# Attention's input weights: split copies kept in DRAM, or raw weights split unit by unit on the chip

### Which function is being tuned?

```python
def _L0_attn_ref(X, ln_w, ln_b, W_in, W_out):
    B, S, D = X.shape                  # 4, 512, 512; 16 heads of 32
    ...
    Xn = (X - mu) * jax.lax.rsqrt(var + LN_EPS) * ln_w + ln_b
    qkv = jnp.einsum('bsd,df->bsf', Xn, W_in)
    Q, K, V = jnp.split(qkv, 3, axis=-1)
    ...
    Q, K = (_rope(Q), _rope(K))
    scores = jnp.einsum('bhqd,bhkd->bhqk', Q, K) / jnp.sqrt(jnp.float32(Dh))
    probs = jax.nn.softmax(scores, axis=-1)
    ctx = jnp.einsum('bhqk,bhkd->bhqd', probs, V)
    ctx = ctx.transpose(0, 2, 1, 3).reshape(B, S, D)
    out = jnp.einsum('bsd,df->bsf', ctx, W_out)
    return out + X

def _L0_ffn_ref(hidden_states, gate_w, bias, w_gate, w_up, w_down, ws_gate, ws_up, ws_down):
    # 64 experts, 6 for each token, inner size 192
    x = hidden_states.reshape(-1, H)
    router_logits = x @ gate_w
    topk_w, topk_ids = _grouped_topk(router_logits, bias)
    y = _routed_moe(x, topk_w, topk_ids, w_gate, w_up, w_down)
    shared = jax.nn.silu(x @ ws_gate) * (x @ ws_up) @ ws_down
    return (y + shared).reshape(orig_shape)

x = L0_attn_X                          # [4, 512, 512] f32
x = x + 0.5 * _L0_ffn_ref(_layernorm(x, axis=-1), ...)
x = x + _L0_attn_ref(_layernorm(x, axis=-1), L0_attn_ln_w, L0_attn_ln_b, L0_attn_W_in, L0_attn_W_out)
x = x + 0.5 * _L0_ffn_ref(_layernorm(x, axis=-1), ...)
return x
```

### Which lines change?

The stored copies of the split `W_in`, their store, and the casts (ScalarE) and subtractions (VectorE) that made them ahead of attention are taken out. The Q and K columns of a unit are loaded raw, 512 KB in place of 1 MB, into a buffer `qkr`, and split there: VectorE makes the high part at step 11 of a unit, GpSimd the low part at step 12, for the unit three further on. The first unit's Q and K columns and all of V's (1.5 MB) are loaded late in the first layer's experts and split by ScalarE and VectorE after the last expert. SyncE's queue changes its order: expert pair 0 is issued before the stores of the normalized tiles, pair 1 in their midst, pairs 2 and 3 after the input is copied out. One output buffer moves to another place.

```diff
--- before.py
+++ after.py
@@ -102,14 +102,11 @@
 
         s_x = [sem(f"s_x{g}") for g in range(4)]
         s_c, s_ln, s_fw, s_gw = sem("s_c"), sem("s_ln"), sem("s_fw"), sem("s_gw")
-        s_wqk = sem("s_wqk")
-        s_wd = sem("s_wd")
-        s_aw, s_rp, s_wo = sem("s_aw"), sem("s_rp"), sem("s_wo")
+        s_wqk, s_wv, s_rp, s_wo = sem("s_wqk"), sem("s_wv"), sem("s_rp"), sem("s_wo")
 
 
 
         ya_d, yb_d, yc_d = [nc.dram_tensor(n, [T, D], F32, kind="Internal").ap() for n in ("ya_d", "yb_d", "yc_d")]
-        wp_d = nc.dram_tensor("wp_d", [128, 2, 4, 3 * D], F32, kind="Internal").ap()
 
 
         AW = 156 * KB
@@ -160,9 +157,9 @@
         a_ST, a_exp, a_pv, a_dr, a_O, a_x2 = [sem("a_" + x) for x in ("ST", "exp", "pv", "dr", "O", "x2")]
 
 
-        wf = [at("wf", (66 + 12 * c) * KB, [128, 3 * D], F32R) for c in range(4)]
-        wh = [at("wh", (72 + 12 * c) * KB, [128, 3 * D], F32R) for c in range(4)]
-        s_wf = [sem(f"s_wf{c}") for c in range(4)]
+        qk0 = at("qk0", 35 * KB, [128, 4, 2, 128])
+        v0 = at("v0", 39 * KB, [128, 4, D])
+        qkr = at("qkr", AW + 4 * KB, [128, 4, 2, 128])
         w_hi, w_lo = sem("w_hi"), sem("w_lo")
 
 
@@ -213,7 +210,8 @@
                 o += 2 * 1152
                 assert o + 4 * 2048 <= A1 + 32 * KB
                 f.osb = [at("osb", o + j * 2048, [CAP, D]) for j in range(4)]
-                f.osb += [at("osb", A1 + 32 * KB + j * 2048, [CAP, D]) for j in range(NO - 4)]
+                f.osb += [at("osb", A1 + 32 * KB + j * 2048, [CAP, D]) for j in range(3)]
+                f.osb.append(at("osb", 164 * KB if n == 0 else A1 + 38 * KB, [CAP, D]))
                 f.R = [at(f"R{j}", A2 + 4 * KB * j, [128, NT, E]) for j in range(7)]
                 f.keyT = at("keyT", A2 + 32 * KB, [128, T // 2])
                 f.sgs = at("sgs", A2 + 36 * KB, [128, 2, S])
@@ -419,7 +417,7 @@
             if third == 0:
                 e.wait_ge(a_xT, i + 1)
                 if i == 0:
-                    e.wait_ge(s_aw, 32)
+                    e.wait_ge(w_lo, 2)
                 turn(e, ("V", i), a_V, i + 1)
             bk = bank(has["V", i])
             for n in range(4 * third, 4 * third + 4):
@@ -433,7 +431,7 @@
             if third == 0:
                 if k == 0:
                     e.wait_ge(a_xT, 4 * b + 4)
-                    e.wait_ge(s_wqk, 32 * u + 32)
+                    e.wait_ge(w_lo, u + 2 if u else 1)
                 turn(e, ("P", u, k), a_cos, 2 * u + k + 1)
             bk = bank(has["P", u, k])
             for n in range(4 * third, 4 * third + 4):
@@ -674,17 +672,19 @@
                 e.wait_ge(f_shc, 16 * f.n + i + 1)
                 e.dma_start(f.y[1][128 * i:128 * i + 128, :], f.XN[:, i % 4, :]).then_inc(s_ys[i % 4], 16)
 
-        def act_cast(e, c):
-            e.wait_ge(s_wf[c], 16)
-            e.copy(wh[c][:, :], wf[c][:, :].bitcast(F32)).then_inc(w_hi, 1)
+        def act_first_weights(e):
+
+            e.wait_ge(f_d, E)
+            e.wait_ge(s_wqk, 32)
+            e.copy(wqk[:, 0, :, :, :], qk0[:, :, :, :]).then_inc(w_hi, 1)
+            e.wait_ge(s_wv, 16)
+            e.copy(wv[0][:, :, :], v0[:, :, :]).then_inc(w_hi, 1)
 
         def act_route(e, f):
             SC, W = f.R[0][:, :, :], f.R[5][:, :, :]
             e.preload_act_table(ACT.Sigmoid)
             e.wait_ge(f_lg, f.n + 1)
             e.activation(SC.rearrange("p (a i) e -> p a (i e)", a=2), ps[2][:, :, :], ACT.Sigmoid).then_inc(f_sc, 1)
-            if not f.n:
-                act_cast(e, 3)
             act_shared_silu(e, f, 0)
             act_shared_silu(e, f, 1)
             act_shared_silu(e, f, 2)
@@ -822,10 +822,9 @@
                 act_root(e, f1, g)
                 for i in range(4 * g, 4 * g + 4):
                     act_tile(e, f1, i)
-                    if i in (5, 8, 10):
-                        act_cast(e, (5, 8, 10).index(i))
             act_route(e, f1)
             act_experts(e, f1)
+            act_first_weights(e)
             for r in range(2):
                 scattered(e, f1, E - 2 + r)
             act_attention(e)
@@ -892,9 +891,17 @@
             e.tensor_tensor(f.hTs[gq % 2][:, 0, :], f.sgs[:, 0, :], bank(bu), ALU.mult)
             e.tensor_tensor(f.hTs[gq % 2][0:64, 1, :], f.sgs[0:64, 1, :], bank(br)[64:128, :], ALU.mult).then_inc(f_hs, 1)
 
-        def dve_rest(e, c):
-            e.wait_ge(w_hi, c + 1)
-            e.tensor_tensor(wf[c][:, :], wf[c][:, :].bitcast(F32), wh[c][:, :].bitcast(F32), ALU.subtract).then_inc(w_lo, 1)
+        def dve_first_weights(e):
+
+            e.wait_ge(w_hi, 1)
+            e.tensor_tensor(wqk[:, 1, :, :, :], qk0[:, :, :, :], wqk[:, 0, :, :, :].bitcast(F32), ALU.subtract).then_inc(w_lo, 1)
+            e.wait_ge(w_hi, 2)
+            e.tensor_tensor(wv[1][:, :, :], v0[:, :, :], wv[0][:, :, :].bitcast(F32), ALU.subtract).then_inc(w_lo, 1)
+
+        def dve_weights(e, u):
+
+            e.wait_ge(s_wqk, 32 * u + 32)
+            e.tensor_copy(wqk[:, 0, :, :, :], qkr[:, :, :, :]).then_inc(w_hi, 1)
 
         def dve_route(e, f):
             SC, SB, P1, P2, SEL, W, P3 = [r[:, :, :] for r in f.R]
@@ -989,9 +996,6 @@
             e.wait_ge(f_step, 21 * f.n + R_EQ)
             e.wait_ge(f_pst, 5 * f.n + R_REST)
             e.scalar_tensor_tensor(out=P1, in0=P2, scalar=float(T), in1=W, op0=ALU.mult, op1=ALU.add).then_inc(f_step, 1)
-
-            if not f.n:
-                dve_rest(e, 3)
 
             e.wait_ge(f_kT, f.n + 1)
             src = ps[2][:, :, :].rearrange("p a b -> p (a b)")
@@ -1216,6 +1220,8 @@
                         dve_center(e, new[T_AT.index(j + 1)])
                     if new_halves(u) is not None and j in H_AT:
                         dve_halve(e, new_halves(u) + H_AT.index(j))
+                    if j == 11 and u + 3 < NU:
+                        dve_weights(e, u + 3)
                     if u == NU and j in (8, 10, 12, 14):
                         dve_result(e, u - 4 + (j - 8) // 2)
                         dve_moments(e, f2, u - 4 + (j - 8) // 2)
@@ -1231,10 +1237,9 @@
                 dve_root(e, f1, g)
                 for i in range(4 * g, 4 * g + 4):
                     dve_tile(e, f1, i)
-            for c in range(3):
-                dve_rest(e, c)
             dve_route(e, f1)
             dve_experts(e, f1)
+            dve_first_weights(e)
             for r in range(2):
                 scattered(e, f1, E - 2 + r)
             dve_attention(e)
@@ -1307,7 +1312,13 @@
                 e.wait_ge(s_yx[i // 4], 32)
             e.tensor_tensor(X[:, i, :], X[:, i, :], Y1[:, i, :], ALU.add).then_inc(a_add, 1)
 
+        def pool_weights(e, u):
+
+            e.wait_ge(w_hi, u + 2)
+            e.tensor_tensor(wqk[:, 1, :, :, :], qkr[:, :, :, :], wqk[:, 0, :, :, :].bitcast(F32), ALU.subtract).then_inc(w_lo, 1)
+
         def pool_attention(e):
+            e.wait_ge(w_lo, 2)
             e.memset(St[0][96:98, 1, :, :].bitcast(F32), 1.0).then_inc(a_ones, 1)
             e.wait_ge(a_ones, 1)
             e.wait_ge(a_xT, 4)
@@ -1324,6 +1335,8 @@
                         rotate(e, u + 2, (3, 6).index(j))
                     if far and j in S_AT and u > -2:
                         rest(e, u + 2, S_AT.index(j))
+                    if j == 12 and u + 3 < NU:
+                        pool_weights(e, u + 3)
                     if u == -1 and j == 10:
                         for i in range(8, NT):
                             pool_add(e, i)
@@ -1404,16 +1417,18 @@
                     e.wait_ge(f_d, 64 * f.n + 2 * (q - 1 - NR) + 2)
                     load_down(e, f, q - 1)
 
-        def store_part(e, c):
-            e.wait_ge(w_lo, c + 1)
-            for a, src in enumerate((wh[c], wf[c])):
-                e.dma_start(wp_d[:, a, c, :], src[:, :].bitcast(F32)).then_inc(s_wd, 16)
-
         def fetch(e, u):
+            w = W_in.rearrange("(p c) n -> p c n", c=4)
             for k in range(2):
                 o = D * k + 128 * (u % 4)
-                e.dma_start(wqk[:, :, :, k, :].bitcast(F32).rearrange("p a c n -> p (a c) n"),
-                            wp_d[:, :, :, o:o + 128].rearrange("p a c n -> p (a c) n")).then_inc(s_wqk, 16)
+                to = (qkr if u else qk0)[:, :, k, :]
+                e.dma_start(to, w[:, :, o:o + 128]).then_inc(s_wqk, 16)
+
+        def first_weights(e):
+
+            e.wait_ge(f_gu, 2 * 24 + 2)
+            fetch(e, 0)
+            e.dma_start(v0[:, :, :], W_in.rearrange("(p c) n -> p c n", c=4)[:, :, 2 * D:3 * D]).then_inc(s_wv, 16)
 
         def again(e, g):
             for y, x in ((ya_d, X), (yb_d, Y1)):
@@ -1423,11 +1438,8 @@
             for i in range(4):
                 for y, x in ((ya_d, X), (yb_d, Y1)):
                     e.dma_start(x[:, i, :], y[128 * i:128 * i + 128, :]).then_inc(s_y0[i], 16)
-            fetch(e, 0)
             e.dma_start(rp[:, :, :], rope).then_inc(s_rp, 16)
             again(e, 1)
-            for k in range(2):
```

(16 more changed lines are left out.)

### What does the profiler show before the change?

One profiled execution on the slowest core, in us unless ns is written; L12 is line 12 of the kernel. 1 busy time (PEld: TensorE's weight loads), 2 busy tenths in 40 slices (PEclk: granted clock), 3 DMA queues, 4 the chain that ended last, 5 costly groups with the idle time before them and its releaser, 6 DMA issues.

```text
span 1319.2 us, 26369 instructions
## 1 busy us (share of the span) xinstructions
PE 1211.5 (92%) x10296; PEld 784.5 (59%) x10296; DVE 619.8 (47%) x1154; ACT 509.1 (39%) x1302; POOL 503.5 (38%) x407
## 2 busy tenths in 40 slices
PE   7998999999996889999999999999998999999970
PEld 5534777777675656655665565564335777777740
DVE  6993122222214767777777776623890222222220
ACT  3312111111112377887888788751122111111100
POOL 0033455555542463332233233000213555555543
PEclk9998999999998999999999999999998999999995
DMA  9899999999998954344443533332949999999977
GB/s 349 338 393 339 333 318 323 323 318 317 310 281 238 292 124 99 97 103 117 119 109 92 153 81 81 97 121 74 349 160 298 331 320 325 320 321 321 309 193 133
DMA packets 199451, 307.31 MB, mean 233 GB/s; under 512 B 21665, under 2 KB 120353, under 8 KB 199329
## 3 DMA queue, kind: packets, MB, share of 16 engines
q1 hardware_dynamic: 165712, 237.53, 56.0%
q0 software_dynamic: 23808, 57.69, 19.1%
q10 hardware_dynamic: 9808, 10.42, 2.4%
HBM read 222.47 MB, written 61.87 MB: 216 GB/s over the span
## 4 chain that ended last, share of the span: by engine, by line
PE 62%; DMA 17%; DVE 9%; issue 5%; ACT 4%; POOL 2%; SPq 0%; ACTq 0%; POOLq 0%; DVEq 0%
PE ps L376 14%; DMA out<-osb,tok 8%; PE ps L392 8%; PE ps L441 5%; PE ps L484 4%; PE ps L472 4%; PE ps L452 4%; PE ps L498 4%; DMA yc_d<-osb,tok 3%; DMA ya_d<-osb,tok 3%; PE ps L359 3%; PE ps L427 2%; PE ps L323 2%; PE ps L324 2%; PE ps L535 2%
## 5 line engine op out<-in xcount | busy, mean ns | idle before, releaser
L376 PE MATMUL ps<-bufT,gu 128*64 128x96 f32 x6144 | 307.2, 257 | 13.2 <-issue 12.7
L376 PEld LDWEIGHTS ps<-bufT,gu 128*64 128x64 f32 x6144 | 290.8, 174 | 28.1 <-issue 20.8
L1128 DVE TENSOR_REDUCE Mx<-ps 128x1 f32<-128x512 f32 x256 | 170.6, 684 | 73.6 <-PE ps L452 73.2
L751 ACT ACTIVATE ps<-ps,Mx 128x512 f32<-128x512 f32 x256 | 174.7, 684 | 37.1 <-DVE Mx L1128 36.4
L392 PE MATMUL ps<-wd,h 64*96 64x512 f32 x768 | 180.4, 602 | 3.2 <-DVE osb L1045 3.2
L1035 DVE TENSOR_TENSOR h<-sg,ps 128x288 f32<-128x288 f32 x64 | 29.1, 455 | 322.1 <-PE ps L376 270.4
L764 ACT ACTIVATE PT<-ps 128x512 f32<-128x512 f32 x256 | 158.2, 618 | 48.1 <-PE ps L472 45.8
L706 ACT COPY bufT<-ps 128x384 f32<-128x384 f32 x128 | 60.3, 476 | 292.8 <-PE ps L359 187.7
L1257 POOL DMA_INDIRECT buf<-xn_d,tok x128 | 129.9, 1015 | 98.9 <-issue 54.6
L1045 DVE TENSOR_SCALAR osb<-ps,gt 96x512 f32<-96x512 f32 x128 | 89.8, 741 | 132.7 <-PE ps L392 118.2
L452 PE MATMUL ps<-St 96*128 96x512 f32 x256 | 118.3, 479 | 9.1 <-ACT ps L751 6.3
(11 more groups left out here) (157 smaller groups left out, 1626.0 us busy)
## 6 DMA issues: line engine op xcount, KB each, us to landing
gu<-in_L_ffn_w_gate SPq DMA_DIRECT2D x128, 384.0 KB
gu<-in_L_ffn_w_up SPq DMA_DIRECT2D x128, 384.0 KB
wd<-in_L_ffn_w_down SPq DMA_DIRECT2D x192, 256.0 KB
St<-HL SPq DMA_DIRECT2D x186, 128.0 KB, 2.3
wqk<-wp_d SPq DMA_DIRECT2D x32, 512.0 KB, 5.2
xn_d<-XN SPq DMA_DIRECT2D x24, 256.0 KB, 4.4
X<-in_L_attn_X SPq DMA_DIRECT2D x4, 1024.0 KB, 10.5
ya_d<-X SPq DMA_DIRECT2D x4, 1024.0 KB, 19.1
```

Source lines behind the costliest of these rows:

```text
L376: t = e.matmul(bk[64 * k:64 * k + 64, CAP * j:CAP * j + CAP], gu[:, 2 * k + m, c, j:F:3], f.bufT[(2 * q + k) % 4][:, c, :], start=(c == 0) ...
L751: e.activation(bk, bk, ACT.Exp, bias=Mx[:, qt, hl:hl + 1], accum_out=Dn[:, qt, hl:hl + 1]).then_inc(a_den, 1)
L1128: e.tensor_reduce(Mx[:, qt, hl:hl + 1], bank((4, 5, 7)[n % 3]), AX, ALU.max, negate=True).then_inc(a_max, 1)
```

### How long did it take before?

| | before |
|---|---|
| measured time, median of 3 | 1325.72 us (1325.49 to 1326.41) |
| profiled execution, its own time | 1321.47 us |
| its span in the trace | 1319.2 us |
| busy: PE / DVE / ACT / POOL | 1211.5 / 619.8 / 509.1 / 503.5 us |
| weight loads of TensorE (PEld) | 784.5 us |
| DMA | 307.31 MB, mean 233 GB/s |
| HBM read / written | 222.47 / 61.87 MB |

### Faster or slower?

New time over old: 1.0081, so slower.

| | before | after |
|---|---|---|
| measured time, median of 10 | 1325.61 us | 1337.01 us |
| ratio, 95% interval | | 1.0081 (1.0059 to 1.0102) |
| profiled execution, its own time | 1321.47 us | 1333.43 us |
| its span | 1319.2 us | 1331.6 us |
| busy: PE / DVE / ACT / POOL | 1211.5 / 619.8 / 509.1 / 503.5 us | 1215.3 / 628.1 / 507.0 / 537.2 us |

A forecast was written before the change was run, and what follows sets the result against it. In the first feed-forward layer TensorE was taken to bound the routing and DMA the experts. Terms -1.5 - 5.5 + 2 - 3 + 1.5 = -6.5 us gave 1319 us, range 1305 to 1327 us.

The forecast's parts named there:

- the price of the work added in the units: In 15 of 16 attention units, a VectorE copy and GpSimd subtraction of 1024 columns, mostly absorbed by score buffers: 1 to 2 us lost.
- The strongest way to end slower: In attention, each unit's copy delays score maxima by its full 1.1 us, 16 us against 10 gained: 1332 us; chance of slower 0.13.
- the late loads: At the first layer's end, 1.5 MB fetched behind the last weights but beside the last scatters: 2 us lost.
- the 9 MB less ahead of the experts: First feed-forward layer: routing weights' store releases the next expert load 8 us earlier, so the DMA-bound stage ends 5 to 6 us sooner.
- The removed casts: First feed-forward layer, between the first tiles: removing ScalarE casts of 1.47 us may give back 1.5 us.
- the subtraction inside the routing: First layer's routing: this VectorE subtraction is hidden, as VectorE waits 1.08 us for TensorE before writing the token list.
- Attention's start: Start of attention, TensorE busy 16.55 of 20 us at a DMA share of 0.93: gets back 3 us.

### Why was the prediction wrong?

The prediction was 1319 us, 6.5 us faster; the kernel took 1337 us, 0.6 to 1.0% longer than before.

**The main cause.** The low part of a unit's Q and K weights is now made on GpSimd, in a fixed place of its queue. For unit 2 that place is behind eight additions (10.32 us) and a memset (1.80 us). The split itself takes 2.34 us, but it ends at 480.5 us, while TensorE has been ready for the projection since 474.7. It waits 5.91 us, and the granted clock stands at 0.50 from 480 to 485 us; its first group of four matmuls takes 2.05 us and not 1.09. With a shorter wait of 1.72 us at unit 1, the first projection of unit 3 starts 12.9 us later, counted from that of unit 0, than before the change. Two runs show it from both sides. With VectorE in place of GpSimd for the low parts of units 1 and 2, 10 us of these came back in the trace, and the kernel took 1331.5 us, so 5 of 11 us by the medians. With one GpSimd operation of 2.78 us put in that place of the kernel before, and the projection waiting for it, the way from unit 1 to unit 3 grew by 10.1 us, and the kernel took 1333.8 us instead of 1325.4. Of the 10.1 us, 1.4 lie at unit 1, ahead of the operation, where this execution had a granted clock of 0.66 without any cause in the edit; such a dip may be part of the changed kernel's loss at unit 1 as well. With the split merely moved ahead of the additions, 7.1 us came back in the trace.

The Trainium skill, PSUM — Partial Sum Buffer, section "Engine vs sequencer instructions", says that the queues of ScalarE, VectorE and GpSimd are strictly first in, first out; the timelines agree, as the split followed the memset at 478.14 us though its input was ready from 468.9.

**The step that failed: the price of the work added in the units.** It was put at 1 to 2 us in all, from the durations of the two operations and the slack of the score buffers; in the trace it was 12.9 us up to unit 3 and 2.0 us behind it, and 11.4 us between the medians of the whole kernel. The size was near for units 3 to 15, which lost 2.0 us. For unit 2 duration was the wrong measure. A wait ends when the operation ends, and that is set by what stands ahead of it in its engine's queue. The profile before had the numbers: the eight additions and the memset hold GpSimd from 462.5 to 474.3 us, and the projection of unit 2 started at 470.7. A subtraction of some 2.3 us behind them could not end before 476.6, about 6 us late. A busy share of 38% makes GpSimd look like an engine with time to spare; in these 12 us it has none.

**The strongest way to end slower was a wrong one.** It had each unit's copy hold up the score maxima by 1.1 us, 16 us in all. (Its 1332 us also left out the 2 us that the prediction itself put on the late loads; with them it is 1334.) The copy takes 0.68 us in most units; the lower end of its price, 1.0 us, was scaled from a cast on ScalarE. From unit 3 on only two units lost 1.0 us each, two of the three in which VectorE also splits the next batch's four tiles. With the copies and subtractions of units 3 to 15 cut from 1024 to 32 columns the stretch from unit 3 to unit 15 fell from 312.2 to 309.6 us, against 310.2 before the change, so this is all that these units pay.

**The clock was left out.** The sum held no term for what TensorE loses after a wait. With matmuls of no use put into the waits the granted clock stayed at 1.00 from 475 us on, and the stretch from unit 2 to unit 3 took 25.4 us against 29.6: up to 4.2 us. In the kernel before, with the one GpSimd operation put in, the same stretch grew by 2.2 us. The whole kernel did not gain from the added matmuls (1341.3 us), because they outran the waits by 3.0 and 2.5 us: up to unit 3 only 0.2 us were left. The Trainium skill, TensorE: Matmul & The Clock Gate, section "What's actually happening", says that a gate passes part of the clock's pulses by how busy TensorE has been; the two levels of 0.50 and 1.00 agree, and so does their change at unit 2 with the added matmuls; the 0.66 ahead of unit 1, while added matmuls ran, is not explained.

**Nothing was left at the start of attention of the 9 MB less ahead of the experts.** The prediction gave them 5.5 us, by an earlier release of the next expert load. The release did come, at 96.56 us instead of 107.47, 10.9 us earlier. But the load behind it is released by the token list, at 112.97 instead of 113.20, and in the kernel before part of the earlier one had been moved by then (1.6 MB of all traffic since 107.5 us). Most of the lead ran out as idle DMA (stretches of the changed kernel):

```profile
105.00:110.00 5.00, 5.00 (x11) 1.41 (x10) 4.26 (x7) 1.19 (x2) 0.00 (x0) 1.00 0.37 139
110.00:115.00 5.00, 5.00 (x11) 1.60 (x11) 0.44 (x2) 1.61 (x3) 1.10 (x1) 1.00 0.36 104
```

A gain through a queue of loads has to be followed to the next release, and not only to the first. What was left reached the end of the experts: the last expert load was issued 4.3 us earlier (379.4 against 383.7 us), and the last block of matmuls started 3.2 us earlier (394.06 against 397.28). But the last scatter of the layer started at 404.6 against 404.5. Whether the 1.5 MB loaded late took those 3 to 4 us, for which the prediction had 2, or the chain of scatters would have ended there anyway, was not tried.

**The small gains.** The removed casts were to give 1.5 us before the routing; the first unit of attention starts at 430.9 against 430.8 us, so nothing is seen of them there. (That start lay between 429.2 and 437.2 us in the profiled executions of all kernels, so a gain of a us or two could not be seen.) That the subtraction inside the routing was hidden held. Attention's start was to gain 3 us from 3 MB less: the DMA share from 440 to 460 us fell from 0.93 to 0.84, but unit 1 started 1.6 us later there, counted from unit 0, by the wait for its own split. Less DMA did not help where GpSimd's queue ended last.

What stays open: of the 6 us that remain when VectorE makes the low parts, the traces place 3.0 us before unit 3 and 2.0 us in two later units. Of the 3.0 us some 1.5 are slow groups at unit 1, of the kind that the unchanged code shows in another execution; for the rest no run took the copy away alone.

### What carries over to other kernels?

Before an operation is moved to an engine that is mostly idle, look up what stands ahead of it in that engine's own queue at the one time when it is needed first, and count from the end of that; the start-up of a pipeline, where backlog work is packed in, is the place to look. A step of a few us that TensorE has to wait for costs more than itself, here 2 to 4 us more, as its clock falls. Bytes taken out of a busy stretch are worth time only if the next load that waits for nothing else can start earlier. And before a difference of 1 or 2 us between two profiles is put down to an edit, look for it in a run whose code is the same at that place.

### What was not expected of the hardware?

VectorE's operations on SBUF take longer beside GpSimd's. Its copy of 1024 columns took 0.68 us in most units and 1.17 to 1.19 us while GpSimd ran its additions; a subtraction of 1024 columns took 1.21 us after the last expert, with no addition beside it, and 2.19 us beside them. The Trainium skill, SBUF — State Buffer, section "SBUF: two separate sides", says that GpSimd and VectorE, when VectorE works in one of its two-port modes or reads two inputs from SBUF, contend for a shared pair of ports that one of them holds for a whole instruction. The added time agrees: 0.5 and 1.0 us are less than one addition of 1.24 us, the most that one such wait could last.
